# Fourth stage of a graph network: root and normalisation moved to ScalarE, segment means padded to 128 rows, longer lags

### What is the reference?

```python
def _layernorm(x, axis=-1, eps=1e-05):
    m = jnp.mean(x, axis=axis, keepdims=True)
    v = jnp.var(x, axis=axis, keepdims=True)
    return (x - m) / jnp.sqrt(v + eps)

# third layer: each row gets the mean of its segment
sums = jax.ops.segment_sum(input, seg_ids, num_segments=s)
means = sums / counts[:, None]
return means[seg_ids]

# fourth layer: projection to 128 columns, aggregation over the edges, projection back
h = x @ W_conv
msg = h[row] * norm[:, None]
out = jax.ops.segment_sum(msg, col, num_segments=N)
return (out + b_conv) @ W_lin + b_lin

x = _layernorm(x + _L2_gnn_ref(x, edge_index_t), axis=-1)
x = _layernorm(x + _L3_gnn_ref(x, edge_index, ...), axis=-1)
```

### What does the change do?

The state takes the sum of the tile and its means in place. ScalarE takes the square root of the variances of two tiles at a time and applies the normalisation; VectorE takes the reciprocal and the offset (mean times reciprocal, negated) for two tiles at a time and no longer applies anything. GpSimd only adds the constant row. The two 80-row matmuls of the segment means become 128-row matmuls, with padding keys of -1 that select nothing. The normalised tile has four buffers in place of two, and the lags grow: on TensorE the transposes from 2 to 7 and the product from 3 to 8, with 8 rounds unrolled in place of 4. The lines that only create semaphores are left out.

```diff
-        keycol = sb(ctx, "keycol", [NT, 1])
+        keycol = sb(ctx, "keycol", [P, 1])
...
+                    V.memset(keycol[:], -1.0)
...
-                    step(V.tensor_copy(keycol[:], psY[0:NT, 5:6]))
+                    step(V.tensor_copy(keycol[0:NT, :], psY[0:NT, 5:6]))
...
-        full = aB[0:NT, :]
+        full = aB[:]
...
-                    V.tensor_copy(full, psF[0:NT, :])
+                    V.tensor_copy(full, psF[:, :])
                 @block.scalar
                 def _(act):
...
-            ek = sb(s, "n3_ek", [NT, 2, P], F32R)
-            xn = sb(s, "n3_xn", [P, 2, D])
+            ek = sb(s, "n3_ek", [P, 2, P], F32R)
+            xn = sb(s, "n3_xn", [P, Q, D])
+            U = 8
+            st = sb(s, "n3_st", [P, U, 6])
+            mv = sb(s, "n3_mv", [P, U, 2])
+            sd = sb(s, "n3_sd", [P, U])
+            rs = sb(s, "n3_rs", [P, U])
+            nb = sb(s, "n3_nb", [P, U])
...
-            fp = sb(s, "n3_full", [NT, 2, D], F32R)
-            ln = Norm(s, "n3", Q)
+            fp = sb(s, "n3_full", [P, 2, D], F32R)
...
                     def load(t, u, r):
-                        sp.dma_start(rid[:, u, :], rid_dram[bass.ds(t, 1), :].to_broadcast([P, P])).then_inc(rid_ld[u], 16)
+                        sp.dma_start(rid[:, u % Q, :], rid_dram[bass.ds(t, 1), :].to_broadcast([P, P])).then_inc(rid_ld[u % Q], 16)
                     def store(t, u, r):
-                    pipe(sp, [(load, 0), (store, 6)], NT, Q)
+                    pipe(sp, [(load, 0), (store, 14)], NT, U)
...
                 def _(pool):
-                    def power(t, u, r):
-                        ln.power(pool, t, u)
-
                     def keep(t, u, r):
-
-                        pool.wait_ge(ln.x_in, t + 1)
-                        nc.gpsimd.tensor_tensor(state(t), xn[:, u % 2, :], cl[:], ALU.add).then_inc(X_in, 1)
-                    pipe(pool, [(power, 0), (keep, 1)], NT, Q)
+                        pool.wait_ge(x_in, t + 1)
+                        nc.gpsimd.tensor_tensor(state(t), xn[:, u % Q, :], cl[:], ALU.add).then_inc(X_in, 1)
+                    pipe(pool, [(keep, 0)], NT, U)
                 @block.vector
                 def _(dve):
...
                     def select(t, u, r):
-                        dve.wait_ge(rid_ld[u], 16 * (r + 1))
+                        dve.wait_ge(rid_ld[u % Q], 16 * (r * (U // Q) + u // Q + 1))
-                        V.tensor_scalar(inm[:, u % 2, :], rid[:, u, :], skey_in[:, bass.ds(t, 1)], None, ALU.is_equal)
-                        V.tensor_scalar(ek[:, u % 2, :], rid[0:NT, u, :], keycol[:], None,
+                        V.tensor_scalar(inm[:, u % 2, :], rid[:, u % Q, :], skey_in[:, bass.ds(t, 1)], None, ALU.is_equal)
+                        V.tensor_scalar(ek[:, u % 2, :], rid[:, u % Q, :], keycol[:], None,
                     def sum_(t, u, r):
-                        wait(dve, ln.x_in, t + 1 - Q)
-                        V.scalar_tensor_tensor(out=ln.y[:, u, :], in0=psM[u % 2][:, :], scalar=rcnt[:, bass.ds(t, 1)],
-                                               in1=state(t), op0=ALU.mult, op1=ALU.add).then_inc(ln.y_in, 1)
+                        V.scalar_tensor_tensor(out=state(t), in0=psM[u % 2][:, :], scalar=rcnt[:, bass.ds(t, 1)],
+                                               in1=state(t), op0=ALU.mult, op1=ALU.add).then_inc(y_in, 1)
                     def statistics(t, u, r):
-                        ln.statistics(dve, t, u)
+                        dve.wait_ge(y_in, t + 1)
+                        dve.nop().then_inc(seen, 1)
+                        V.bn_stats(st[:, u, :], state(t)).then_inc(st_in, 1)
                     def aggregate(t, u, r):
-                        ln.aggregate(dve, t, u)
-
-                    def norm(t, u, r):
-                        wait(dve, X_in, t - 1)
-                        wait(dve, T_done, t - 1)
-                        ln.apply(dve, t, u, xn[:, u % 2, :])
-                    pipe(dve, [(select, 0), (sum_, 1), (statistics, 1), (norm, 2), (aggregate, 1)], NT, Q)
+                        wait(dve, nb_in, t + 1 - U)
+                        dve.wait_ge(st_in, t + 1)
+                        dve.nop().then_inc(seen, 1)
+                        V.bn_aggr(mv[:, u, :], st[:, u, :]).then_inc(mv_in, 1)
+
+                    def invert(t, u, r):
+                        if u % 2:
+                            both = slice(u - 1, u + 1)
+                            dve.wait_ge(sd_in, t + 1)
+                            wait(dve, x_in, t + 1 - U)
+                            V.reciprocal(rs[:, both], sd[:, both]).then_inc(rs_in, 2)
+
+                    def offsets(t, u, r):
+                        if u % 2:
+                            both = slice(u - 1, u + 1)
+                            dve.wait_ge(rs_in, t + 1)
+                            V.scalar_tensor_tensor(out=nb[:, both], in0=mv[:, both, 0], scalar=-1.0, in1=rs[:, both],
+                                                   op0=ALU.mult, op1=ALU.mult).then_inc(nb_in, 2)
+                    pipe(dve, [(select, 0), (sum_, 2), (invert, 6), (statistics, 2), (offsets, 6), (aggregate, 2)], NT, U)
                 @block.scalar
                 def _(act):
+
+                    def deviation(t, u, r):
+                        if u % 2:
+                            both = slice(u - 1, u + 1)
+                            wait(act, rs_in, t + 1 - U)
+                            act.wait_ge(mv_in, t + 1)
+                            nc.scalar.activation(sd[:, both], mv[:, both, 1], ACT.Sqrt, bias=power_of[:, 0:1]
+                                                 ).then_inc(sd_in, 2)
+
+                    def apply(t, u, r):
+                        act.wait_ge(nb_in, t + 1 if u % 2 else t + 2)
+                        wait(act, X_in, t + 1 - Q)
+                        wait(act, T_done, t + 1 - Q)
+                        act.nop().then_inc(seen_act, 1)
+                        nc.scalar.activation(xn[:, u % Q, :], state(t), ACT.Identity, scale=rs[:, u:u + 1],
+                                             bias=nb[:, u:u + 1]).then_inc(x_in, 1)
                     def turned(t, u, r):
...
                     def scale(t, u, r):
-                        wait(act, h_st[u % 2], 16 * (r * 2 + u // 2))
+                        wait(act, h_st[u % 2], 16 * (r * (U // 2) + u // 2))
-                    pipe(act, [(turned, 0), (scale, 1)], NT, Q)
+                    pipe(act, [(turned, 8), (deviation, 3), (apply, 6), (scale, 9)], NT, U)
                 @block.tensor
                 def _(pe):
...
                     def means(t, u, r):
-                        wait(pe, ln.y_in, t - 1)
+                        wait(pe, y_in, t - 1)
                     def turn(t, u, r):
-                        pe.wait_ge(ln.x_in, t + 1)
+                        pe.wait_ge(x_in, t + 1)
-                            last_one = nc.tensor.transpose(psT[u % 2][:, f], xn[:, u % 2, f], ident[:])
+                            last_one = nc.tensor.transpose(psT[u % 2][:, f], xn[:, u % Q, f], ident[:])
                     def product(t, u, r):
...
-                    pipe(pe, [(means, 0), (turn, 2), (product, 3)], NT, Q)
+                    pipe(pe, [(means, 0), (turn, 7), (product, 8)], NT, U)
```

More of the change, by code:

```diff
@@ L1574, in build @@
             X_in = sem("n3_X_in")
+            y_in = sem("n3_y_in")
+            st_in = sem("n3_st_in")
+            mv_in = sem("n3_mv_in")
+            sd_in = sem("n3_sd_in")
+            rs_in = sem("n3_rs_in")
+            nb_in = sem("n3_nb_in")
+            x_in = sem("n3_x_in")
+            seen = sem("n3_seen")
+            seen_act = sem("n3_seen_act")
             T_done = sem("n3_T_done")
```

### Where does the old version spend its time?

How to read it: one execution, slowest core, us unless ns; L and a number is a source line. 1 busy time by engine, 2 the same in 40 slices (tenths; PEclk the granted TensorE clock), 3 DMA queues, 4 the chain that set the end, 5 groups by cost and what they waited for, 6 DMA issues and landing times. The chain is left out here.

```text
span 1792.3 us, 32895 instructions
## 1 busy us (share of the span) xinstructions
PE 1540.3 (86%) x6701; PEld 1065.5 (59%) x6701; DVE 1469.1 (82%) x3153; ACT 905.2 (51%) x1732; POOL 1038.9 (58%) x1157
## 2 busy tenths in 40 slices
PE   4721699999999999956999997799997999969996
PEld 2311477877777777744877776333334777745443
DVE  8875688888888888629999994699996888848887
ACT  6921344444444444314766665588873333314555
POOL 4614666756666656216655553765632777767662
PEclk9965799999999999977999999899998999979999
DMA  1004354545454543215766664666641211125554
GB/s 43 0 5 141 96 158 128 165 126 157 129 163 130 155 139 122 71 63 184 226 220 222 211 218 138 182 199 193 188 141 40 50 49 50 49 56 161 174 171 161
DMA packets 152320, 236.45 MB, mean 132 GB/s; under 512 B 30371, under 2 KB 61715, under 8 KB 152272
## 3 DMA queue, kind: packets, MB, share of 16 engines
q1 hardware_dynamic: 119568, 169.01, 29.2%
q0 software_dynamic: 32704, 66.92, 13.2%
HBM read 203.24 MB, written 68.20 MB: 151 GB/s over the span
## 5 line engine op out<-in xcount | busy, mean ns | idle before, releaser
L1040 PE MATMUL psU<-w2p,gT 128*128 128x512 f32 x960 | 243.6, 403 | 17.9 <-DVE gT L894 17.4
L1030 PE MATMUL psG<-hT,w1p 128*128 128x512 f32 x960 | 235.4, 398 | 6.0 <-DVE hT L889 6.0
L1313 PE MATMUL n_psU<-wt_parts,n_xT 128*128 128x512 f32 x960 | 235.2, 394 | 0.0
L1040 PEld LDWEIGHTS psU<-w2p,gT 128*128 128x128 f32 x960 | 175.6, 189 | 65.3 <-DVE gT L894 20.9
L1030 PEld LDWEIGHTS psG<-hT,w1p 128*128 128x128 f32 x960 | 181.7, 190 | 50.2 <-issue 5.7
L1313 PEld LDWEIGHTS n_psU<-wt_parts,n_xT 128*128 128x128 f32 x960 | 181.7, 189 | 38.2
L820 POOL TENSOR_TENSOR S<-S,sq 128x512 f32<-128x512 f32 x80 | 106.1, 1327 | 149.7 <-ACT sq L989 146.5
L1193 POOL TENSOR_TENSOR X<-X,aB 128x512 f32 (+1 forms) x80 | 115.6, 1451 | 28.2 <-DMA X<-d_dram 28.0
L1386 POOL DMA_INDIRECT n_gA<-table,n_idx x80 | 87.2, 1090 | 57.8 <-issue 56.8
L784 POOL DMA_INDIRECT gA<-in_x,slotidx x80 | 87.7, 1096 | 48.4 <-POOL slotidx L799 35.0
L989 ACT ACTIVATE sq<-ds,real 128x512 f32<-128x512 f32 x80 | 58.0, 725 | 114.1 <-DVE ds L902 114.1
(11 more groups left out here) (330 smaller groups left out, 4030.4 us busy)
## 6 DMA issues: line engine op xcount, KB each, us to landing
xs<-in_x SPq DMA_DIRECT2D x80, 256.0 KB, 4.6
d_dram<-ds SPq DMA_DIRECT2D x80, 256.0 KB, 4.5
X<-d_dram SPq DMA_DIRECT2D x80, 256.0 KB, 3.5
n_x<-in_x SPq DMA_DIRECT2D x80, 256.0 KB, 2.9
table<-n_h SPq DMA_DIRECT2D x80, 256.0 KB, 3.1
n_y<-table SPq DMA_DIRECT2D x80, 256.0 KB
out_x<-n_xo SPq DMA_DIRECT2D x80, 256.0 KB, 2.1
n_rid<-rid_dram SPq DMA_DIRECT2D x80, 64.0 KB, 2.9
```

What stands on the lines that cost most here:

```text
L1030: last_one = mm(psG[m % 2][:, :], w1p[:, i, c, f], hT[:, j, c, :], start=c + i + j == 0, stop=c + i == DC)
L1040: last_one = mm(psU[u % 2][:, :], gT[:, i, c, f], w2p[:, j, c, :], start=c + i + j == 0, stop=c + i == DC)
L1313: last_one = mm(psU[u % 2][:, :], xT[:, u % 2, i, f], wp[:, j, c, :], start=False, stop=c + i == DC)
```

### How fast was the old version?

| what | value |
|---|---|
| median of three executions | 1792.9 us (1791.68 to 1794.59) |
| profiled execution, its own time | 1794.13 us |
| profiled execution, span of the records | 1792.3 us |
| mean granted TensorE clock, share of full speed | 0.938 |
| busy in the span: PE / DVE / ACT / POOL | 86% / 82% / 51% / 58% |
| changed stage, first to last write-back to the state (GpSimd's starts) | 1374.1 to 1582.1 us |
| 1400 to 1550 us of it: PE / DVE / ACT / POOL busy | 150.00 / 134.23 / 54.73 / 113.68 us |
| granted clock in that stretch | 1.00 |

### Did it help?

Slower: a run takes 1.0% more time than it did.

The changed kernel takes 1810.41 us (1809.93 to 1811.78) beside 1792.29 us for the kernel before in the same session: a ratio of 1.0101, with a 95% interval of 1.0083 to 1.0118. It is slower by 1.0%, some 18 us.

The account below looks back on a forecast made before the run. The prediction took TensorE's issue to bound the changed stage, moved work giving nothing; padding at -6 us plus fill and drain at +3 us made -3 us, so 1790 us, between 1783 and 1798.

Parts of the forecast that it names:

- TensorE sets the round: In the changed stage, TensorE's issue was taken as the bound: 2.65 us a round, with no gap left.
- the work taken from VectorE and GpSimd lies off the path: In the changed stage, moving this work off VectorE and GpSimd was to give nothing by itself.
- padding saves 4 to 9 us: Two 80-row segment-means matmuls, 0.54 us a pair, were to speed up with 128 rows: 6 us less over 80 rounds.
- fill and drain cost 3 us: At the stage's ends, seven rounds of means alone and seven of transposes and product alone were to add 3 us.
- The strongest way to the other side: Padding gives nothing, fill and drain cost 0.5 us in each of 14 rounds: 1800 us; slower overall had chance 0.19.
- The rival that the longer chain over ScalarE starves TensorE: Follow-up theory, not in the prediction: in the changed stage TensorE's transposes wait for ScalarE, itself late; no chance given.

### Why was the prediction wrong?

The prediction was 1790 us, 3 us less than before: 6 us saved by the padding of two matmuls, 3 us added by a longer fill and drain (the rounds at both ends of the stage, in which TensorE has only part of its work), and nothing for the work moved from VectorE and GpSimd. Measured were 1810.4 us. The main cause is a collision that the change brought about: GpSimd's addition of the constant row now falls on VectorE's next selection (the comparison that builds a one-hot matrix) and holds it up, which cost 17.3 us of the stage.

- **That TensorE sets the round, 2.65 us without a gap, was right for the kernel before.** A round is TensorE's work from one tile's means to the next tile's; its matmuls' starts leave no gap, at the full granted clock (1.00). With GpSimd's addition held back until VectorE's selections are made, the changed kernel comes back to exactly this round, 2.65 us.
- **That the work taken from VectorE and GpSimd lies off the path, so that moving it changes nothing, was the step that failed.** It priced how long each engine works and not when. GpSimd's addition (1.28 us), once it no longer waits for VectorE's variance, runs into VectorE's selection of the next round, and the selection then ends only 0.08 us after the addition: in every second round it takes 0.79 to 1.40 us instead of 0.29. Two rounds lose 0.9 us of VectorE's time by it on average; VectorE, which then waits for no other engine, sets the pace, and the round grows from 2.65 to 2.89 us, which TensorE spends waiting for ScalarE and through it for VectorE's offsets. With a single wait added that keeps the addition off the selections, the kernel took 1792.15 us (1.0011 times the kernel before, where the change alone took 1810.41 us, 1.0101 times), and the stage 221.2 us instead of 238.5: the collision cost 17.3 us by the profiled stage, and some 16 us by the two ratios. With the addition left out altogether, the stage took 221.1 us.
- The excess of the long selections is 32.3 us, but only 17.3 us came through: VectorE had idle time in each round, which it gave up first. With the collision taken away it waits 24.1 us for TensorE's means in the stage.
- The Trainium skill, "SBUF — State Buffer", section "Who interferes with whom", says that a VectorE `tensor_scalar` can enter a two-port mode, that this mode and GpSimd exclude each other, and that "Whoever issues first gets the shared pair for the whole instruction". The trace agrees as far as it goes: the shut-out selection ended 0.08 us after the addition (1484.79 and 1484.71), though 0.08 is less than the 0.29 us that it takes undisturbed, so part of it had gone by before. It also says that a VectorE instruction with at most one input in SBUF, outside those modes, is not held up; the statistics took their usual 0.69 us beside the addition. The runs show that the overlap costs the time; that the ports are the reason is the page's account, which no run here isolates.
- **That padding saves 4 to 9 us, taken as 6, was wrong: it saves nothing.** The kernel before with the padding alone took 1792.22 us beside 1790.1 (ratio 1.0014, 1.0001 to 1.0028), and the pair took 0.54 us with 128 rows as with 80. The fault was to compare a pair with the mean of long rows of matmuls of another stage and to lay the difference at the number of rows. The starts in the trace show another reason: the first of the pair, which follows matmuls of 128 columns, is 0.316 us ahead of the second, and what comes after the second follows at 0.229; the third stage's 128-row matmuls have the same 0.316 us after their transposes and 0.231 from then on. So the pair is no slower than the same place of a row there. The Trainium skill, "TensorE: Matmul & The Clock Gate", section "LDWEIGHTS (loading the stationary operand)", says that a weight load goes by columns and not by rows; the trace agrees, 192 ns in the median with 80 rows and with 128.
- **That fill and drain cost 3 us came out in size, but in part by luck.** With the collision taken away the stage is 221.2 us against 218.6 before: 2.6 us. The prediction gave its 3 us without a sum, and the 2.6 are the rest of two larger terms: the drain, from the last means to the last product, grew from 8.0 to 14.9 us, and the time from the first means to the last fell from 210.6 to 206.3, in part since a round of means alone takes 2.24 us and not 2.65. Two more rounds of lag, added to the change as it was, cost 240.9 us of stage against 238.5, another 2.4 us.
- **The strongest way to the other side that the prediction named was half right**: the padding gave nothing, but fill and drain did not cost 0.5 us in each of 14 rounds (7 us), and the collision was not among its reasons. The rival that the longer chain over ScalarE starves TensorE is refuted as well: ScalarE still waited up to 1.3 us for the offset with the addition held back, at a round of 2.65 us, and two more rounds of slack left the time at 1814.3 us.

Of the stage's 19.9 us more, 17.3 are the collision, which the prediction did not have, and 2.6 are fill and drain; the padding, which stood at -6, gave 0. The first two are differences of the same three traces, so their sum is no further evidence.

### What carries over to other kernels?

Before a dependency between GpSimd and VectorE is removed, look at what runs beside GpSimd's instruction now and what will run beside it afterwards: a wait that looks like lost time may be what keeps the two from colliding. In the trace, a collision shows as one instruction whose longest time is a multiple of its median and whose end is that of an instruction of the other engine. A wait put on the engine with time to spare, placing its work beside instructions that it does not shut out, cures it: here the whole 17.3 us for one line.

### What did the runs show of the hardware that was not expected?

A small instruction pays for what is left of the large one that it meets: a selection of 0.29 us took up to 1.40 us beside a GpSimd addition of 1.28 us. Two kinds of 32-bit `tensor_scalar` were shut out; the statistics (0.69 us beside the addition) and VectorE's sum from PSUM (0.745 us in the median with the addition beside it, 0.746 with the addition left out) were not. What remained to be done after the addition had ended was short and went with the size: 0.08 us for a selection of 128 columns, 0.28 to 0.29 us for the lengthened normalisations of 512 columns in the kernel before. A normalisation that met only the last 0.24 us of the addition lost nothing. And two matmuls of 512 columns, alone between matmuls of other kinds, take 0.54 us whether their operands have 80 rows or 128. The second begins 0.316 us after the first and the next matmul 0.229 us after the second, as at the start of a row of 128-row matmuls in the third stage (0.316, then 0.231).
